# Rotary products on units of half heads, without the exchange product, and a buffer of its own for the residual input

**Trace summary.** One profiled execution on the slowest core, in us unless ns is written; L12 is line 12 of the kernel. 1 busy time (PEld: TensorE's weight loads), 2 busy tenths in 40 slices (PEclk: granted clock), 3 DMA queues, 4 the chain that ended last, 5 costly groups with the idle time before them and its releaser, 6 DMA issues. The chain is left out here.

```text
span 4740.0 us, 58354 instructions
## 1 busy us (share of the span) xinstructions
PE 3735.1 (79%) x21740; PEld 1782.1 (38%) x21741; DVE 2234.8 (47%) x3777; ACT 2394.6 (51%) x3653; POOL 407.4 (9%) x290
## 2 busy tenths in 40 slices
PE   4878887888788778877887788778877576198889
PEld 2223333433343333333333343334333333176556
DVE  4433565356535643564356435643565554022222
ACT  1868743874487448744874487448733032011111
POOL 1000000000000000000000000000000100522222
PEclk8989998999899989998999899989998788599999
DMA  5434224322532253224322531343133221211111
GB/s 126 94 81 84 60 53 107 79 59 54 116 76 52 63 113 70 52 59 110 75 54 63 109 79 46 68 108 81 47 70 78 55 42 50 85 44 46 39 42 39
DMA packets 195793, 335.04 MB, mean 71 GB/s; under 512 B 30926, under 2 KB 67919, under 8 KB 194272
## 3 DMA queue, kind: packets, MB, share of 16 engines
q1 hardware_dynamic: 184768, 305.12, 29.0%
q0 software_dynamic: 10752, 26.26, 1.8%
HBM read 221.27 MB, written 110.58 MB: 70 GB/s over the span
## 5 line engine op out<-in xcount | busy, mean ns | idle before, releaser
L830 ACT ACTIVATE prob<-slot 128x1024 f32<-128x1024 f32 (+2 forms) x1280 | 1183.5, 938 | 1376.6 <-PE slot L730 894.8
L837 ACT ACTIVATE slot<-slot 128x1024 f32<-128x1024 f32 x1024 | 1044.9, 1021 | 80.2 <-PE slot L738 80.2
L726 PE MATMUL slot<-turned 99*128 99x512 bf16 (+6 forms) x3072 | 803.5, 337 | 296.0 <-issue 89.3
L1068 DVE TENSOR_REDUCE maxes<-slot 128x1 f32<-128x768 f32 (+7 forms) x768 | 704.0, 954 | 316.9 <-PE slot L755 313.7
L738 PE MATMUL slot<-plain 96*128 96x512 bf16 x2048 | 626.6, 398 | 123.9 <-ACT slot L837 67.3
L770 PE MATMUL o_bank<-prob,vs 128*17 128x512 f32 (+3 forms) x6144 | 678.5, 516 | 19.0 <-ACT o_sb L848 8.7
L752 PE MATMUL slot<-turned 96*128 96x512 bf16 (+3 forms) x1536 | 425.7, 357 | 218.7 <-DMA turned<-head_parts 137.3
L726 PEld LDWEIGHTS slot<-turned 96*128 96x128 bf16 (+1 forms) x3072 | 280.8, 100 | 745.1 <-issue 262.9
L730 PE MATMUL slot<-mask_sb,idb 128*128 128x128 bf16 x2048 | 402.6, 225 | 0.0
L868 POOL TENSOR_TENSOR tmp<-tmp,table_sb 128x1024 f32<-128x1024 f32 x68 | 166.4, 2447 | 2647.3 <-ACT tmp L813 1638.3
L752 PEld LDWEIGHTS slot<-turned 96*128 96x128 bf16 x1536 | 133.0, 105 | 509.3 <-DVE maxes L1068 164.3
(11 more groups left out here) (143 smaller groups left out, 3575.0 us busy)
## 6 DMA issues: line engine op xcount, KB each, us to landing
head_parts<-parts SPq DMA_DIRECT2D x312, 256.0 KB
turned<-head_parts SPq DMA_DIRECT2D x455, 128.0 KB, 7.7
plain<-head_parts SPq DMA_DIRECT2D x231, 128.0 KB, 6.9
turned<-head_parts SPq DMA_DIRECT2D x65, 384.0 KB, 5.9
turned<-head_parts SPq DMA_DIRECT2D x65, 256.0 KB, 5.7
plain<-head_parts SPq DMA_DIRECT2D x33, 384.0 KB, 4.7
xs<-in_x SPq DMA_DIRECT2D x10, 1024.0 KB, 17.5
rows<-xn SPq DMA_DIRECT2D x9, 1024.0 KB, 4.3
```

What stands on the lines that cost most here:

```text
L726: last = nc.tensor.matmul(dst, head(turned, g % 2, 1, j, rows_)[:, kb * P:(kb + 1) * P], head(turned, g % 2, 0, j, rows_)[:, lo:lo + w], s ...
L830: nc.scalar.activation(dst.rearrange("p (h n) -> p h n", h=heads)[:, :, 0:w], slot[:].rearrange("p (h n) -> p h n", h=heads)[:, :, 0:w], A ...
L837: nc.scalar.activation(slot[:], slot[:], ACT.Exp, scale=SCALE, accum_out=sums[:, qb, h:h + 1]).then_inc(drained(item), 1)
L1068: nc.vector.reduce_max(maxes[:].rearrange("p (j t) -> p j t", t=TT)[:, j:j + heads, qb], slot[:].rearrange("p (h n) -> p h n", h=heads)[:, ...
```

**Old kernel.**

| what | value |
|---|---|
| median of 3 runs | 4738.03 us (4732.85 to 4738.55) |
| span of the profiled execution | 4740.0 us |
| TensorE matmul busy | 3735.1 us (79%) |
| VectorE busy | 2234.8 us (47%) |
| ScalarE busy | 2394.6 us (51%) |
| GpSimd busy | 407.4 us (9%) |

**Task.**

```python
x = x + attn(layernorm(x))               # num = exp(q_rot k_rot), den = sum exp(q k), causal after den
x = x + ffn(layernorm(x))
# attn:  R[ev,ev]=c, R[ev,od]=-s, R[od,ev]=s, R[od,od]=c;  q_rot = q R
# ffn:   q, k = rope(h Wq.T), rope(ln(h Wdkv.T) Wuk.T)   # x1*cos - x2*sin, x1*sin + x2*cos
#        x = x + softmax(causal(q k.T / 4)) v Wo.T;  x = x + expert_argmax(rmsnorm(x))
```

**Patch.** A unit now holds the first or the second halves of all 16 heads' rotation pairs (the weight rows are reordered on the host), so that a channel and its partner have the same partition in two units. The rotated unit is its own copy times the cosine (GpSimd) plus or minus the other unit's copy times the sine (VectorE, `rotate`); the product with the permutation is gone. `rotary` places the two units of q or k together, and four units stand where units stood two by two. Ahead of the first attention of the first sequence, and ahead of the second of the last, all four units come before the first stack. Input for the first norm lands in `tmp` and not in `plain`; residual input has a buffer `xr`, read half a sequence ahead; the end result is stored from `zs`. The DMA scratch is 8192 bytes.

```diff
-UNITS = [("q", 0), ("k", 0), ("q", 1), ("k", 1)]
+
+
+UNITS = [("q", 0), ("q", 1), ("k", 0), ("k", 1)]
+FIRST = HD // 2
...
+def rotary(a, tensor, at, q):
+
+    u, v = 2 * tensor, 2 * tensor + 1
+    items = [(at, ("proj", a, u, q)), (at, ("cosine", a, u, q)), (at + 1, ("proj", a, v, q))]
+    if a == 0:
+        items += [(at + 1, ("split", a, u, 0, q)), (at + 2, ("parts", a, u, 0, q))]
+    items += [(at + 2, ("rotate", a, u, q)), (at + 2, ("cosine", a, v, q)), (at + 2, ("split", a, u, 1, q)),
+              (at + 3, ("parts", a, u, 1, q))]
+    if a == 0:
+        items += [(at + 3, ("split", a, v, 0, q)), (at + 3, ("parts", a, v, 0, q))]
+    return items + [(at + 3, ("rotate", a, v, q)), (at + 4, ("split", a, v, 1, q)), (at + 4, ("parts", a, v, 1, q))]
...
+    items = [(0, ("getx", q)), (0, ("table", 0, q)), (3, ("stat", 0, 0, q)), (4, ("stat", 0, 1, q)), (4, ("root", 0, q)),
+             (5, ("norm", 0, 0, q)), (6, ("norm", 0, 1, q)), (7, ("turn", "xt0", 0, q)),
+             (8, ("turn", "xt0", 1, q)), (27, ("v", 0, 0, q)), (30, ("v", 0, 1, q))]
+    return sorted(items + rotary(0, 0, 12, q) + rotary(0, 1, 21, q), key=lambda x: x[0])
...
+             (9, ("op", 0, 0, q)), (11, ("op", 0, 1, q)),
+             (12, ("stat", 1, 0, q)), (13, ("stat", 1, 1, q)), (13, ("root", 1, q)),
+             (14, ("root", 4, q)), (14, ("norm", 1, 0, q)), (15, ("norm", 1, 1, q)),
+             (16, ("turn", "xt1", 0, q)), (17, ("turn", "xt1", 1, q)), (18, ("lat", q)), (19, ("stat", 3, 0, q)),
+             (19, ("stat", 3, 1, q)), (20, ("root", 3, q)), (21, ("norm", 3, 1, q)),
+             (22, ("turn", "lt", 0, q)), (32, ("v", 1, 0, q)), (34, ("v", 1, 1, q))]
+    return sorted(items + rotary(1, 0, 20, q) + rotary(1, 1, 27, q), key=lambda x: x[0])
...
-def parted(items):
-
-    later = [x for x in items if x[1][0] in ("proj", "swap", "sine", "cosine", "split", "parts")
-             and UNITS[x[1][2]][1] == 1]
-    before = [x for x in items if x not in later]
-    return before, [(max(0, at - later[0][0]), item) for at, item in later]
...
-    before, later = parted(project_first(0))
-    return (alone(before) + [("group", 0, 0, 0)]
-            + attention(0, 0, merged(groups, later, [x for x in project_first(1) if x[1][0] not in ("v", "table")]))
+    return (alone(project_first(0)) + [("group", 0, 0, 0), ("residual", 0)]
+            + attention(0, 0, merged(groups, [(at + NSTEP + 2, x) for at, x in project_first(1) if x[0] not in ("v", "table")]))
...
-            + second_attention(0, merged(project_first(2), [(3 * NSTEP, ("group", 0, 0, 2))])))
+            + second_attention(0, merged([(0, ("residual", 1))], project_first(2), [(3 * NSTEP, ("group", 0, 0, 2))])))
...
-    before, later = parted(project_second(0))
-    return (alone(merged(finish(-1), before)) + [("group", 1, 0, 0)] + alone(merged(later, maxima(0, 0, 2)))
+    return (alone(merged(finish(-1), project_second(0))) + [("group", 1, 0, 0)] + alone(maxima(0, 0, 2))
...
-        x_plain = plain[:, 0, 0, :].bitcast(F32).rearrange("p (t d) -> p t d", t=TT)
+        x_tmp = tmp[:, 2 * T:4 * T].rearrange("p (t d) -> p t d", t=TT)
...
-                            prior = plan.last_before(lambda k: k[0] == "pv" and k[1] == 0, item)
-                            if prior:
-                                sp.wait_ge(pv_done, plan.pv[prior] + 1)
+                            prior = plan.last_before(lambda k: k[0] == "split" and k[3] == 1, item)
+                            if prior and not starts:
+                                sp.wait_ge(split_done, plan.job[prior] + 1)
...
-                            if plan.last_before(lambda k: k[0] == "rows", item):
-
-                                sp.wait_ge(rows_out, 48)
-                            sp.dma_start(xs[:], x_of(q)).then_inc(residual_landed, 16)
+                            prior = plan.last_before(lambda k: k[0] == "op" and k[1:3] == (0, 1), item)
+                            if prior:
+
+                                wait_drained(sp, prior)
+                            sp.dma_start(xr[:], x_of(q)).then_inc(residual_landed, 16)
...
-                                sp.dma_start(scratch[row, 8 * blk:8 * blk + 8, t],
+                                sp.dma_start(scratch[row, :, t, FIRST * blk:FIRST * (blk + 1)],
...
-                                turn = plan.last_before(lambda k: k[0] == "turn" and k[1] == "xt0", item)
-                                if turn and par == 0:
-
-                                    filled(sp, turn)
...
-                            sp.dma_start(rows_q[:, :, D:2 * D], xs[:]).then_inc(rows_out, 16)
+                            sp.dma_start(rows_q[:, :, D:2 * D], zs[:]).then_inc(rows_out, 16)
...
-                    def swap(key):
-
-                        a, u, q = key[1:]
-                        wait_drained(pe, ("proj", a, u, q))
-                        slot = take(key)
-                        for half in range(2):
-                            cols = slice(half * HALF, (half + 1) * HALF)
-                            last = nc.tensor.matmul(slot[:, cols], perm_sb[:, a, :], qs[plan.swap[key] % 2][:, cols],
-                                                    start=True, stop=True)
-                        give(key, last)
...
+                            a, u = item[1:3]
+                            prior = plan.last_before(lambda k: k[0] == "rotate", item)
+                            if prior:
+
+                                act.wait_ge(rot_done, plan.rotate[prior] + 1)
+                            prior = plan.last_before(lambda k: k[0] == "split" and k[3] == 0 and k[2] % 2 == u % 2, item)
+                            if prior:
+                                act.wait_ge(split_done, plan.job[prior] + 1)
                             slot = filled(act, item)
-                            nc.scalar.activation(qs[n % 2], slot[:], ACT.Copy).then_inc(drained(item), 1)
+                            nc.scalar.activation(qs[u % 2], slot[:], ACT.Copy).then_inc(drained(item), 1)
...
+                        elif kind == "cosine":
+
+                            a, u = item[1:3]
+                            wait_drained(pool, ("proj", a, u, q))
                             tables = plan.last_before(lambda k: k[0] == "table", item)
                             pool.wait_ge(table_landed, 32 * (plan.table[tables] + 1))
+                            n = plan.cosine[item]
                             if n >= 1:
 
                                 pool.wait_ge(rot_done, n)
-                            nc.gpsimd.tensor_tensor(cosq, qs[n % 2], table_sb[:, 0, :], ALU.mult).then_inc(cos_done, 1)
+                            nc.gpsimd.tensor_tensor(cosq, qs[u % 2], table_sb[:, 0, :], ALU.mult).then_inc(cos_done, 1)
...
-                        elif kind == "sine":
-                            key = ("swap", *item[1:])
+                            nc.vector.tensor_copy(qs[u % 2], slot[:]).then_inc(drained(item), 1)
+                        elif kind == "rotate":
+                            a, u = item[1:3]
+                            n = plan.rotate[item]
                             tables = plan.last_before(lambda k: k[0] == "table", item)
                             dve.wait_ge(table_landed, 32 * (plan.table[tables] + 1))
-                            slot = filled(dve, key)
-                            nc.vector.tensor_tensor(rot, slot[:], table_sb[:, 1, :], ALU.mult).then_inc(drained(key), 1)
-                        elif kind == "cosine":
-
-                            wait_drained(dve, ("swap", *item[1:]))
-                            n = plan.cosine[item]
+                            wait_drained(dve, ("proj", a, u ^ 1, q))
+                            prior = plan.last_before(lambda k: k[0] == "split" and k[3] == 1, item)
+                            if prior:
+
+                                dve.wait_ge(split_done, plan.job[prior] + 1)
+                            link(nc.vector.tensor_tensor(rot, qs[(u ^ 1) % 2], table_sb[:, 1, :], ALU.mult))
                             dve.wait_ge(cos_done, n + 1)
-                            nc.vector.tensor_tensor(rot, rot, cosq, ALU.add).then_inc(rot_done, 1)
+                            nc.vector.tensor_tensor(rot, cosq, rot, ALU.add if u % 2 else ALU.subtract).then_inc(rot_done, 1)
...
-                            if item[1] == 0 and h == 0:
-                                dve.wait_ge(bias_added, plan.residual[("residual", q)] + 1)
-                            dst = zs if item[1] == 1 else xs
                             slot = filled(dve, item)
-                            part = dst[:, 4 * h:4 * h + 4, :].rearrange("p t d -> p (t d)")
-                            nc.vector.tensor_tensor(part, slot[:], part, ALU.add).then_inc(drained(item), 1)
+                            src, dst = ((xr, xs), (zs, zs))[item[1]]
...
-    nc = bacc.Bacc("TRN2", target_bir_lowering=False, num_devices=1)
```

(63 more changed lines are left out.)

67 lines of the change are left out of this document (20 added, 47 removed).

**Estimate beforehand.** TensorE was taken to set the pace, nearly always busy in the first attention and mixed with VectorE's maxima in the second. Seven passes gave -110 us, start and end +32: -78 us, 4660 us, between 4590 and 4740.

**Outcome.** The kernel now needs 1.1% more time.

The changed kernel took 4788.23 us (median of 3 runs, 4785.22 to 4793.1), a ratio of 1.0109 to the kernel before (95% interval 1.0091 to 1.0127): 50 us slower. Its profiled execution spans 4786.6 us against 4740.0 us. TensorE's matmul busy time is 3696.2 us (before 3735.1), VectorE's 2243.7 us (2234.8), ScalarE's 2393.1 us (2394.6).

What follows compares the result with a forecast made beforehand.

Steps and rivals of the forecast that it cites:

- 16 us gained: Each of seven loop passes: 15.8 + 3 + 6 - 9, about 16 us, giving -110 us in all.
- Product off TensorE: Loop: exchange product's 32 TensorE records, 15.8 us a pass, mostly come off the span; seven passes give about 111 us.
- Waits for the sine pass: Loop: TensorE waited 7.8 us a pass for slots VectorE's sine pass held; some 3 us expected back.
- Loop's end: Units end by step 25, ahead of the next sequence's stack load; of TensorE's 15.6 us wait, about 6 return a pass.
- Denser VectorE work: Second attention, steps 12 to 25: four units beside one group's maxima make TensorE wait for slots; about 9 us a pass lost.
- Start: Before the loop: first stack waits for four units, not two; about 25 us more, less some 8 shed by the attention.
- End: After the loop: last sequence loses its overlap where VectorE is busy 24.91 of 30 us; about 15 us lost.
- the 76 us that I counted: Second attention, steps 12 to 25: some 76 us of VectorE work in thirteen steps estimated to take nearer 60 before.
- The strongest way to slower: Dense VectorE delays stores, stack, maxima: some 20 us a pass, nothing back at loop's end; about 4778 us; slower chance 0.17.

**Why the prediction was wrong.**

**Main cause.** The change takes a product off TensorE but moves VectorE's unit work in among the row maxima of the second attention, and that costs more than the product returns there. In the pass looked at, 27 us of VectorE stood before in the last sixteen of the 48 steps, where no maxima are taken; after, under 3 us. All four units must now be stored before the next sequence's first stack can be loaded, so they are placed to end by step 25. Two of them run into a group's maxima, and the other two into the maxima of the next group. In steps 12 to 27 of that pass VectorE's busy time rose by 19.7 us and the time by 20.1. Steps 4 to 31 grew by 32.6 us a pass; the last sixteen gave back 26.6. That made the second attention 5.9 us a pass longer, and the first lost 1.6 us, where it should have gained; together the 7.5 us a pass in the loop make up 45 of the 50 us. Two runs show that it is the work and its place. With the units of the old kernel moved onto the maxima of two groups, and nothing else changed, the kernel took 4859.7 us, 1.0257 of the time before. With three of four passes of each split (the cut of a unit into three bf16 parts) left out of the changed kernel, for the units among the maxima, it took 4642.79 us, some 145 us less than changed, and steps 12 to 19 of the pass looked at got shorter by 14.1 us for 14.5 us of VectorE taken out.

**The mechanism.** Scores, maxima and projections take three slots of accumulators in turn. A score for a maximum holds its slot until VectorE has reduced it. When VectorE is at a unit, TensorE comes round to that slot and waits: 27.3 us of such waits in a pass, 7.6 before. The Trainium skill (Perfetto Trace Analysis, Optimization Strategy) says that the same gap repeating on the engine that should be saturated can mean that too few buffers are free for the next tile; the trace agrees, with these 19 waits a pass for a slot. With these waits the granted clock falls: 0.80 in steps 12 to 19 against 0.92 before, a mixture of 2.4 and 1.2 GHz. In the pass looked at it falls to 1.2 GHz four times in these steps, each time within or at the end of one of their four longest waits for a maximum (2.7, 5.9, 4.8 and 1.8 us). The same 219 matmuls took 41.40 us at 0.80, and 36.62 us at 0.89 with the split passes left out. How much of the 14.1 us saved there is TensorE running faster, and how much a shorter wait, isn't separated. Over the whole program the same 21468 matmul records took 3696.2 us in the changed kernel and 3600.7 us in the old order with the product alone left out. The Trainium skill (TensorE: Matmul & The Clock Gate, HAM oscillation) describes this for waits for DMA: a wait between two bursts of matmuls drops the clock, and the next burst begins at half speed; the trace agrees for waits for a slot, with the four falls just named (0.80 on the mean of these steps).

**The step that failed.** Per pass the forecast was 16 us gained, and 7.5 us were lost. About half of the difference lies in each attention. For the second, the price of the denser VectorE work was too small. For the first, the forecast took half of the product as sure gain and set nothing against it, though VectorE's work and TensorE's were placed more densely there too.

Point by point:

- **Product off TensorE, 15.8 us a pass, 111 us in all.** Too large for the old order: left out of the old kernel alone the product was worth some 43 us, 5.9 us a pass in the first attention, the rest at the start and the end, and none in the second attention, where TensorE came sooner to the load of the last group's stack and to the loop's end, and waited there. There busy time of the pacing engine was an upper bound, since two waits for DMA stood behind it. In the changed kernel, where the loop's end no longer waits on late stores, putting its TensorE time back cost some 101 us, 11.9 us a pass. So the removal was worth about that in the new order, and the rest of the change cost some 150 us.
- **Waits for the sine pass, 3 us a pass.** These waits are gone, but all waits of TensorE for a maximum grew from 17.8 to 33.3 us a pass.
- **Loop's end, 6 us a pass back.** About right: the gap went from 18.6 to 11.1 us.
- **Denser VectorE work, 9 us a pass lost.** This is the main step that failed. The kind of wait was right, and the size was wrong. Steps 4 to 31 lost 32.6 us a pass; the last sixteen gave back 26.6, of which 7.5 are the loop's end, so the net loss is 13.5 us even if the product returned nothing in the second attention, and 18.3 if it returned the 4.8 us that its time cost there when put back. VectorE was not full: in steps 12 to 25 it was busy 57.5 of 77.7 us, not the 76 us that I counted. Time was added nearly one for one all the same (11.5 us for 11.6 of VectorE), in steps that had taken 66 us and not 60. I had also overlooked that the norm moved onto maxima (steps 4 to 11, 27.1 to 36.8 us), and I left out the clock. What of these 9.7 us is the norm's place and what its 16 transposes isn't known: with the norm moved behind the maxima, and a projection into the same steps, they took 41.3 us.
- **Start, 17 us lost.** Wrong: the first stack came about 21 us later, but the attention behind it, without the units, ran as much shorter; the first pass began at 347.8 us (348.1).
- **End, 15 us lost.** Wrong by a sign: from the loop's last exponent to the first one behind the loop the program took 167.4 us (183.7), and the last sequence's second attention took 1.2 us longer.

The strongest way to slower that the prediction named, dense VectorE work that costs some 20 us a pass (4778 us), is near the measured time partly by luck: it had nothing back at the loop's end, which gave 7.5 us, and it still took the whole product as gained in the first attention.

**The first attention.** The prediction took the product's gain there as sure. It would have been 5.9 us a pass, and the first attention got 1.6 us longer, a difference of 7.5 us. One cause is shown. VectorE's two units stand close together ahead of a copy of the value product's sums that TensorE waits for, 4.9 us in one pass, a wait that isn't there before. With three of four split passes left out there, the first attention got 4.4 us a pass shorter and that wait was gone. A second is shown in part. The value projections moved from steps 44 and 46 to 32 and 34, and in steps 36 to 39 the clock was 0.74 to 0.93 over six passes, where it had been 0.93 to 1.00. With the two value projections moved there, the same first attention got 3.4 us a pass shorter, 1.5 of it in steps 36 to 39, at a clock of 1.00, and 1.9 in the steps that they left. Both together would make 7.8 us, if they add up, which was not tried. Putting all of that work back to the later steps did not return the time (259.0 us for 257.5): the trace shows TensorE there in one wait of 5.8 us for a norm and one of 4.4 us for a stack.

**What stays open.** No run placed the work of all units so that both the steps among the maxima and the loop's end are spared: with norm and units moved off the maxima the kernel took 4784.17 us, since the second attention won 16.3 us in steps 4 to 31 and lost 14.2 at the end, where the load of the next stack waited for the last unit, and the start lost 18 us once. Whether a placement exists that gives the product's full gain isn't known. Nor did a run leave the same split passes out of the old kernel, so what VectorE's work cost in its old place isn't measured. The new buffers and the smaller DMA scratch were not tried alone; behind the attentions they show no cost: from the last exponent to the end both profiled executions take 767 us.

**What to carry to other kernels.**

Before you move work of an engine that is not the bottleneck, look at what else that engine does in the steps it goes to; a mean load of 60% over an attention says little about steps in which the engine frees a buffer that others wait for. Here nearly every microsecond added to such steps was added to their time, and TensorE's clock fell as well, though VectorE was busy only 57.5 of 77.7 us in them. Price a removed product by what stands behind it: where the next wait is for a transfer, part of the saving only makes that wait longer. And give every stage that is packed more densely a price of its own.

**What the runs showed of the hardware that was not expected.**

More work of TensorE in a stretch made it shorter: steps 36 to 39 of the first attention took 25.3 us on the mean of six passes at a mean granted clock of 0.74 to 0.93, and 23.8 us at 1.00 with two value projections moved into them. In the fourth pass it was 26.76 us with 116 matmuls at 0.74, and 23.80 us with 130 at 1.00. In the steps among the maxima, the same 219 matmuls were busy 41.40 us at 0.80 and 36.62 us at 0.89; the first is 13% more.
